# Projecting one batch's context inside the other batch's attention steps

**Profile.** How to read it: one execution, slowest core, us unless ns; L and a number is a source line. 1 busy time by engine, 2 the same in 40 slices (tenths; PEclk the granted TensorE clock), 3 DMA queues, 4 the chain that set the end, 5 groups by cost and what they waited for, 6 DMA issues and landing times.

```text
span 372.8 us, 9402 instructions
## 1 busy us (share of the span) xinstructions
PE 348.6 (93%) x3653; PEld 154.9 (42%) x3653; DVE 203.5 (55%) x511; ACT 233.8 (63%) x399; POOL 8.3 (2%) x25
## 2 busy tenths in 40 slices
PE   7989999779999999999998999879979999999994
PEld 7445555423222222222236647634433443354331
DVE  8899998964243234223355874775423543633341
ACT  3789999988999999999995673510312222132210
POOL 3500000000000000000000000000000000000000
PEclk9999999869999999999999999998989999999997
DMA  7612200000000000000006999940956899999920
GB/s 250 236 58 81 92 0 0 2 0 2 3 3 0 0 0 0 0 0 0 0 4 217 362 330 357 322 157 9 323 178 203 289 332 352 350 342 343 336 54 28
DMA packets 18110, 52.32 MB, mean 140 GB/s; under 512 B 1216, under 2 KB 4768, under 8 KB 18080
## 3 DMA queue, kind: packets, MB, share of 16 engines
q1 hardware_dynamic: 18080, 51.91, 42.1%
HBM read 72.19 MB, written 0.26 MB: 194 GB/s over the span
## 4 chain that ended last, share of the span: by engine, by line
PE 71%; DVE 19%; ACT 4%; issue 3%; DMA 2%; SPq 1%; ACTq 0%; DVEq 0%
PE proj L549 18%; PE scores L540 12%; PE proj L801 11%; PE turn L839 9%; PE av L854 4%; PE scores L749 3%; DVE arena L1143 3%; DVE arena L1151 2%; PE scores L816 2%; DVE rs_h L1131 2%; DVE rs_y L1137 2%; PE scores L495 2%; DMA arena<-ctxT_dram 2%; PE scores L626 2%; DVE arena L1167 2%
## 5 line engine op out<-in xcount | busy, mean ns | idle before, releaser
L981 ACT ACTIVATE arena<-scores 128x1024 f32<-128x1024 f32 x128 | 118.3, 1246 | 3.5 <-PE scores L540 3.5
L549 PE MATMUL proj<-arena 128*18 128x256 f32 x1024 | 81.4, 391 | 0.3 <-ACT arena L981 0.3
L540 PE MATMUL scores<-arena 64*128 64x256 f16 x512 | 51.3, 280 | 2.9 <-ACT arena L981 2.1
L472 PE MATMUL proj<-arena 128*128 128x512 f16 x192 | 45.7, 379 | 0.0
L1266 DVE TENSOR_SCALAR arena<-proj 128x256 f32 (+1 forms) x16 | 6.8, 425 | 67.9 <-PE proj L549 67.9
L801 PE MATMUL proj<-arena 128*32 128x352 f32 x448 | 41.1, 486 | 1.9 <-issue 1.9
L1059 ACT ACTIVATE arena<-turn 128x256 f16<-128x256 f32 x28 | 10.7, 383 | 47.1 <-PE turn L839 47.1
L540 PEld LDWEIGHTS scores<-arena 64*128 64x128 f16 x512 | 15.0, 95 | 59.1 <-ACT arena L981 49.3
L839 PE MATMUL turn<-arena 128*32 128x256 f32 (+1 forms) x448 | 33.7, 390 | 0.0
L1379 DVE COPY arena<-scores 128x256 f32<-128x256 f32 x32 | 13.6, 424 | 30.3 <-PE scores L817 30.3
L549 PEld LDWEIGHTS proj<-arena 128*18 128x18 f32 x1024 | 17.2, 96 | 28.4 <-issue 27.3
(11 more groups left out here) (235 smaller groups left out, 465.4 us busy)
## 6 DMA issues: line engine op xcount, KB each, us to landing
arena<-moe_w_dram SPq DMA_DIRECT2D x16, 1920.0 KB, 11.8
arena<-moe_w_dram SPq DMA_DIRECT2D x48, 608.0 KB
arena<-ctxT_dram SPq DMA_DIRECT2D x8, 512.0 KB, 4.1
arena<-moe_w_dram SPq DMA_DIRECT2D x16, 192.0 KB, 13.8
arena<-shared_w_dram SPq DMA_DIRECT2D x1, 960.0 KB, 5.1
arena<-wkv_dram SPq DMA_DIRECT2D x1, 512.0 KB, 3.5
wqk_sb<-wqk_dram SPq DMA_DIRECT2D x1, 512.0 KB, 7.2
xres<-x_dram SPq DMA_DIRECT2D x1, 256.0 KB, 2.7
```

The costliest lines, as they stand in the source:

```text
L472: last = nc.tensor.matmul(pj[c % 2][:, :], ctx_hl[:, slot, ch, at:at + P], wkv_hl[:, wh, kt, :], start=(kt == 0 and n == 0), stop=(kt == K ...
L540: last = nc.tensor.matmul(sc[cp % 2][:, at:at + 256], k_stage[rows, slot, c * P:(c + 1) * P], q_stage[rows, slot, 0:256], start=True, stop ...
L549: last = nc.tensor.matmul(pj[slot][32 * j:32 * j + 2 * VW, 0:2 * P], v_stage[:, slot, 2 * cp + half, two * 2 * VW:(two + 1) * 2 * VW], pro ...
L981: nc.scalar.activation(probs[:, cp % 4, :], sc[cp % 2][:, :], ACT.Exp, scale=XD ** -0.5 / QK_UP ** 2).then_inc(probs_ready, 1)
```

**Starting point.**

| | us |
|---|---|
| median of 3 runs (lowest, highest) | 376.37 (373.64, 380.56) |
| the profiled execution | 375.36 |
| its span | 372.8 |
| TensorE matmul busy | 348.6 |
| ScalarE busy | 233.8 |
| VectorE busy | 203.5 |
| exponentials, L981, 128 of them, busy | 118.3 |
| one eviction of a projection, three operations, L904, L905, L908, means | 0.405, 0.405, 0.417 |
| spacing of the three on ScalarE at 45 us (45.00, 45.28, 45.54, next operation 45.80) | 0.80 in all |
| first exponential starts, last one starts | 75.5, 196.2 |

**Computes.**

```python
# x: (2, 128, 256); context: (2, 2048, 256); 32 heads of 8
q = layernorm(x) @ Wq.T
k_raw, v_raw = context @ Wk.T, context @ Wv.T      # head by head, k and v interleaved
q, k = rmsnorm(q), rmsnorm(k)                      # over the 8 of each head
scores = einsum('bhnd,bhmd->bhnm', q, k) * 8 ** -0.5
x = x + einsum('bhnm,bhmd->bhnd', softmax(scores), v)
x = x + self_attention(layernorm(x))               # 16 heads of 16
x = x + moe(layernorm(x))                          # 64 experts, top 6, and 2 shared
```

**Change tried.** Batch 0's units now all come before batch 1's. Only batch 0's chunks are projected before attention. Batch 1's chunks are projected in halves of three matmuls between the attention steps 0 to 53, into the bank `av`; their evictions stand between exponentials. Their keys are normalised two chunks at a time, with the inverse root by a Newton iteration on VectorE instead of ScalarE's root, transposed in halves between later steps, and copied by VectorE. Group 3's keys are transposed in steps 1 to 4. The loops are written out, so keys and values are read where they lie and the staging copies go; queries are stored once, with the other half of the heads masked to zero. The expert loads wait for the last merge instead of the last attention unit.

```diff
-UNITS = [(0, 0), (0, 1)]
-for _g in range(NG - 2):
-    UNITS += [(1, _g), (0, _g + 2)]
-UNITS += [(1, NG - 2), (1, NG - 1)]
+UNITS = [(b, g) for b in range(B) for g in range(NG)]
+FIRST = CPB // GRP
+DUO = 2
+def project_step(c, kt):
+    return int((2 * (c - CPB) + kt) * 1.7)
+def turn_step(c):
+    if c < CPB:
+        return 1 + c - (CPB - GRP)
+    duo, second = divmod(c - CPB, DUO)
+    return project_step(CPB + DUO * duo + 1, 1) + 11 + 2 * second
+TAKE_KV_AT = {project_step(c, 1) + 1: c for c in range(CPB, CHUNKS)}
+NORM_AT = {project_step(CPB + DUO * duo + 1, 1) + 3: duo for duo in range(DUOS)}
+TAKE_KEYS_AT = {turn_step(c) + 2: c for c in range(CPB, CHUNKS)}
...
-            sp.wait_ge(av_ready, 2 * NG)
+            sp.wait_ge(merged, B)
...
+            def project_later(c, kt):
+                if kt == 0:
+                    if c % GRP == 0:
+                        pe.wait_ge(ctx_lo, c // GRP + 1)
+                    if c == CPB:
+                        pe.wait_ge(turn_free, CPB - GRP)
+                    else:
+                        pe.wait_ge(kv_taken, c)
+                project_half(av, c, kt)
...
+            def turn_keys_later(c, gs):
+                if gs[0] == 0:
+                    if c < CPB:
+                        pe.wait_ge(normed, FIRST)
+                    else:
+                        pe.wait_ge(normed, FIRST + (c - CPB) // DUO + 1)
+                    if c == CPB - GRP:
+                        pe.wait_ge(turn_free, CPB - GRP)
+                    else:
+                        pe.wait_ge(last_taken, c - (CPB - GRP))
+                turn_part(turn_bank[:, :].bitcast(F16), c, gs)
...
-            pe.wait_ge(kv_taken, CHUNKS)
+            pe.wait_ge(q_taken, B)
+            scores(0)
+            scores(1)
             pe.wait_ge(sums_cleared, 1)
...
+            for s in range(2 * NG * PAIRS):
+                pe.wait_ge(probs_ready, s + 1)
+                if s + 2 < 2 * NG * PAIRS:
+                    scores(s + 2)
+                weigh(s)
+                if s in TURN_AT_ONCE:
+                    turn_keys_later(TURN_AT_ONCE[s], range(NG))
+                if s in PROJECT_AT:
+                    project_later(*PROJECT_AT[s])
+                if s in TURN_AT:
+                    c, part = TURN_AT[s]
+                    turn_keys_later(c, range(part * NG // 2, (part + 1) * NG // 2))
+                if s == (NG + 2) * PAIRS:
+                    merge(0)
...
+                for odd in range(2):
+                    last = nc.scalar.activation(q_bd[:, :, b, odd * P:(odd + 1) * P], src, ACT.Copy,
+                                                scale=parity[:, odd:odd + 1])
...
+            for s in range(2 * NG * PAIRS):
+                act.wait_ge(scores_ready, s + 1)
+                nc.scalar.activation(probs[s % 4], sc[s % 2][:, :], ACT.Exp,
+                                     scale=XD ** -0.5 / QK_UP ** 2).then_inc(probs_ready, 1)
+                if s in TAKE_KV_AT:
+                    take_kv(TAKE_KV_AT[s])
...
+            def normalise_duo(duo):
+                dve.wait_ge(kv_taken, CPB + DUO * duo + DUO)
+                step.then(v.tensor_reduce(t_, sq.rearrange("p (h d) -> p h d", d=XD), AX, ALU.add))
+                step(v.tensor_scalar(x_, t_, 1.0 / XD, RMS_EPS, ALU.mult, ALU.add))
+                step.then(v.tensor_scalar(h_, t_, -0.5 / XD, -0.5 * RMS_EPS, ALU.mult, ALU.add))
+                step.then(v.tensor_scalar(t_.bitcast(U32), x_.bitcast(U32), 1, 0x7FFFFFFF,
+                                          ALU.logical_shift_right, ALU.bitwise_xor))
+                step.then(v.tensor_scalar(y_, t_, SEED, None, ALU.mult))
+                for _ in range(3):
+                    step.then(v.tensor_tensor(t_, y_, y_, ALU.mult))
+                    step.then(v.tensor_tensor(t_, t_, h_, ALU.mult))
+                    step.then(v.scalar_tensor_tensor(out=y_, in0=t_, scalar=1.5, in1=y_, op0=ALU.add, op1=ALU.mult))
...
+                dve.wait_ge(turned, CPB if duo < 2 else CPB + DUO * (duo - 1))
+                step.then(v.tensor_copy(to[:, :, 0:XD], n3))
+                step.then(v.tensor_tensor(to[:, :, XD:2 * XD], n3, to[:, :, 0:XD], ALU.subtract))
+                v.tensor_copy(to[:, :, 2 * XD:], to[:, :, 0:2 * XD]).then_inc(normed, 1)
...
+            def take_keys(c):
+                dve.wait_ge(turned, c + 1)
+                v.tensor_copy(kT[:, :, c * P:(c + 1) * P],
+                              turn_bank[:, :].bitcast(F16).rearrange("p (g n) -> p g n", g=NG)).then_inc(last_taken, 1)
...
+            for s in range((NG + 1) * PAIRS):
+                if s in SPLIT_AT:
+                    split_ctx(SPLIT_AT[s])
+                if s in NORM_AT:
+                    normalise_duo(NORM_AT[s])
+                if s in TAKE_KEYS_AT:
+                    take_keys(TAKE_KEYS_AT[s])
+                if s % PAIRS == 1 and s > PAIRS:
+                    take_av(s // PAIRS - 1)
```

More of the change, by code:

```diff
@@ L56 @@
 U32 = mybir.dt.uint32
-UNITS = [(0, 0), (0, 1)]
-for _g in range(NG - 2):
-    UNITS += [(1, _g), (0, _g + 2)]
-UNITS += [(1, NG - 2), (1, NG - 1)]
+UNITS = [(b, g) for b in range(B) for g in range(NG)]
+FIRST = CPB // GRP
+DUO = 2
+DUOS = CPB // DUO
+def project_step(c, kt):
[5 more added lines that the diff above has]
+    return project_step(CPB + DUO * duo + 1, 1) + 11 + 2 * second
+PROJECT_AT = {project_step(c, kt): (c, kt) for c in range(CPB, CHUNKS) for kt in range(KT)}
+assert len(PROJECT_AT) == CPB * KT
+TURN_AT = {turn_step(c) + part: (c, part) for c in range(CPB, CHUNKS) for part in range(2)}
+TURN_AT_ONCE = {turn_step(c): c for c in range(CPB - GRP, CPB)}
+TAKE_KV_AT = {project_step(c, 1) + 1: c for c in range(CPB, CHUNKS)}
+NORM_AT = {project_step(CPB + DUO * duo + 1, 1) + 3: duo for duo in range(DUOS)}
+TAKE_KEYS_AT = {turn_step(c) + 2: c for c in range(CPB, CHUNKS)}
+SPLIT_AT = {project_step(GRP * (grp - 1) - 1, 1) + 2: grp for grp in range(FIRST + 2, GROUPS)}
+assert len(TURN_AT) == 2 * CPB and max(TAKE_KEYS_AT) < 8 * NG + 5
 ROUTED = [("first", u) for u in range(QUAD)]
@@ L172, in perceiver @@
         eps_sb = sb("eps_sb", [P, 2])
+        parity = sb("parity", [P, 2])
         table_out = sb("table_out", [P, 5])
@@ L217, in perceiver @@
         room = carve(arena[:, 0:SCRATCH])
-        wq_sb = room(KT * D).rearrange("p (k n) -> p k n", k=KT)
-        wkv_sb = room(KT * 2 * D).rearrange("p (k n) -> p k n", k=KT)
         wkv_hl = room(KT * 2 * D).bitcast(F16).rearrange("p (two k n) -> p two k n", two=2, k=KT)
[L221 to L231, removed]
-        q_raw = h[:, :, :].rearrange("p b n -> p (b n)")
-        probs = room(4 * 1024).rearrange("p (u n) -> p u n", u=4)
+        q_bd = room(NG * B * P).bitcast(F16).rearrange("p (g b n) -> p g b n", g=NG, b=B)
+        av_room = room(NG * 2 * P)
+        probs_room = room(2 * 1024)
+        wq_sb = av_room[:, 0:KT * D].rearrange("p (k n) -> p k n", k=KT)
+        wkv_sb = av_room[:, KT * D:3 * KT * D].rearrange("p (k n) -> p k n", k=KT)
+        q32 = probs_room[:, 0:B * XH * 2 * XD].bitcast(F16).rearrange("p (h r) -> p h r", h=B * XH)
+        q_sq = probs_room[:, 1024:1024 + B * D]
+        q_raw = h[:, :, :].rearrange("p b n -> p (b n)")
+        k32_words = GRP * XH * 2 * XD
+        spare = arena[:, k32_at:k32_at + k32_words]
+        probs = [probs_room[:, 0:1024], probs_room[:, 1024:2048], spare[:, 0:1024], spare[:, 1024:2048]]
+        av_hl = [a.bitcast(F16).rearrange("p (u two n) -> p u two n", u=NG, two=2)
+                 for a in (av_room, arena[:, SCRATCH:SCRATCH + NG * 2 * P])]
         ring_at = [arena[:, SCRATCH + n * UNIT_W:SCRATCH + (n + 1) * UNIT_W] for n in range(RING)]
@@ L355, in _ @@
                 sp.dma_start(dst, src).then_inc(attn_in, 16)
[L356 to L360, removed]
+            for grp in range(2, GROUPS):
+                sp.wait_ge(ctx_lo, grp - 1)
+                load_ctx(grp % 2, grp)
             def load(slot, into, src_w):
@@ L460, in rows @@
                 return last
[L463 to L468, removed]
-                for kt in range(KT):
[L470 to L480, removed]
+            def project_half(bank, c, kt):
+                grp, at = c // GRP, c % GRP * P
+                for n, (ch, wh) in enumerate(HALVES):
+                    last = nc.tensor.matmul(bank[:, :], ctx_hl[:, grp % 2, ch, kt * GRP * P + at:kt * GRP * P + at + P],
+                                            wkv_hl[:, wh, kt, :], start=(kt == 0 and n == 0),
+                                            stop=(kt == KT - 1 and n == 2))
+                if kt == KT - 1:
+                    last.then_inc(kv_ready, 1)
@@ new lines, in turn_part, with turn_keys @@
+            def turn_part(dst, c, gs):
+                slot, at = c // GRP % 2, c % GRP * XH
+                if c >= CPB:
+                    slot, at = 1, (c - CPB) % (2 * DUO) * XH
+                for g in gs:
```

(205 more changed lines are left out.)

45 lines of the change are left out of this document (15 added, 30 removed).

**After the run.** Run time went up by 4.8%.

| | before | after |
|---|---|---|
| median, us (5 runs each) | 376.37 (372.72 to 380.56) | 392.69 (389.99 to 393.51) |
| ratio to before, 95% interval | | 1.048 (1.044 to 1.052) |
| span of the profiled execution | 372.8 | 387.9 |
| first exponential starts | 75.5 | 46.3 |
| last exponential starts | 196.2 | 213.5 |

Ratios compare executions in the usual state, not those at a lower granted clock, with executions of the kernel before from the same session (median 374.4 us beside the first four experiments, 376.2 us beside the last two), so they differ a little from quotients of the medians above.

What follows compares the result with a forecast made beforehand. The prediction took VectorE to set the pace before attention and TensorE to become the limit in the mixed attention steps. Its terms, -30 + 2 + 20 + 3 - 2 = -7 us, gave 369.5 us, range 361 to 380.

Steps and rivals of the forecast that it cites:

- The added TensorE work: In the 68 attention steps holding batch 1's projections and transposes, TensorE needs 82 us against ScalarE's 62: 20 us more.
- the waits: In the mixed attention steps, projections share one bank and transposes another, adding an estimated 3 us.
- The gain at the start: Before attention, only group 2's normalisation is awaited instead of group 6's, so the first exponential comes 29.95 us earlier.
- the masked queries: Before attention, they cost ScalarE two more copies, about 2 us.
- TensorE's cost of one attention step: In attention, TensorE alone needs about 0.77 us a step at full clock, where a step takes 0.91 us.
- The added matmuls: Between attention steps, each chunk adds six projection matmuls, about 1.30 us, and eight transposes; sixteen chunks take 28 us.
- The slower case that was named: In attention, VectorE's normalisation delays key copies; TensorE waits 2 us for each of eight pairs: about 384 us; slower, chance 0.16.
- Two small terms: Slow first attention steps that a warmer TensorE may avoid, 2 us less; expert weights after the merge, up to 1 us later.

Runs made afterwards that it cites:

- the first four experiments: Kernel before with half-column exponentials, 369.0 us; changed kernel without batch 1's work, 343.6 us; with fewer projection matmuls, 382.3 us; with eviction one exponential later, 385.0 us.
- the last two: Changed kernel with eviction one exponential later plus fewer batch 1 projection matmuls, 376.7 us; with that later eviction plus fewer ScalarE eviction operations, 383.9 us.

**Why the prediction was wrong.**

**The main cause.** The change put about 32 us of TensorE work into attention steps in which TensorE was already full, and the new hand-overs between engines added some 13 us of TensorE idle time. Together that is 45 us, more than the 29 us that the shorter start gave. With batch 1's projections, evictions, normalisation and transposes left out of the steps the kernel took 343.6 us against 392.7. With the exponentials of the kernel before computed for half their columns, its steps still took 0.88 us instead of 0.91: that is the room there was.

**Where the sum went wrong.** The forecast was 369.5 us and 392.7 came, 23 us more. The added TensorE work was to lengthen the stretch by 20 us and lengthened it by about 32; the waits were put at 3 us and were 13. These two terms are the miss; each of the others was off by about 3 us or less.

**The gain at the start was right.** Attention was to start 29.95 us earlier, because it no longer waits for batch 1's keys, less 2 us for the masked queries; its first exponential moved from 75.5 to 46.3 us, 29.2 us.

**The step that failed: TensorE's cost of one attention step, taken as 0.77 us.** The forecast took half of the 1.53 us between steps at a granted clock of 0.50, and so saw 0.14 us of room in every 0.91 us step. The changed kernel's chain shows a step's two parts, 0.32 us for the scores and 0.56 us for weights times values, 0.88 us together. The values' eight matmuls take 0.56 us at full clock and 0.99 us at half, the four score matmuls 0.32 and 0.54 (the rest of the 1.53 us). The low clock doubles neither time, so halving the slow step gave too little. Over 68 steps the error is 7.5 us. The trace of the kernel before already held the warning: TensorE was busy 49.71 of the 50 us from 100 to 150 us, and the chain that ended last lay 90% on its matmuls from 110 to 200 us (L549 the values, L540 the scores):

```profile
by line: PE proj L549 55.2%; PE scores L540 34.8%; ACT arena L981 5.0%; issue 1.8%; PE turn L578 1.0%; PE scores L495 1.0%; DVE arena L1266 0.5%; DVE arena L1267 0.5%; PE av L578 0.3%; ACTq L986 0.0%; ACTq L980 0.0%
...
127.47 0.56 PE proj L549 x8
```

ScalarE was busy throughout as well. Both were true: the two engines were level.

**The added matmuls were under-sized.** A projection matmul was taken as 0.22 us, from six in a row in 1.30 us; three take 0.75 to 0.77 in the changed kernel's chain, 0.25 each, so 96 of them are 24 us and not 21. A half transpose is 0.22 to 0.38 us there, against the 0.23 assumed. The Trainium skill, "TensorE: Matmul & The Clock Gate", section "Back-to-back issue gap", gives about 216 ns as the isolated gap for 512 columns at full clock, and 131 ns for a sustained stream of weight loads and matmuls. Six in a row took 217 ns each in the kernel before and the threes of this mixture 250 ns each, so here the first figure is met at best and the second never; the measurement decides.

**The waits were named but under-sized, at 3 us.** They were 13: TensorE was idle for 14.5 us in the 103.6 us of the mixed stretch, against 1.3 us in as many steps before. One reason was the place of the eviction. In ScalarE's queue it stood directly behind an exponential that was over before the projection was done, so ScalarE stood 26.2 us and the following exponentials came late. With the eviction moved one exponential later, the two halves of a projection in neighbouring steps and the work behind them shifted by at most one step, the kernel took 385.0 us: 8 us came back (with some 5 us of uncertainty), and TensorE's idle time fell from 14.5 to 6.5 us. By the trace, what was left is 3.5 us for the very first exponential and 5.1 us for VectorE's key copies (waits are listed a little longer than the idle time that they leave). No run took VectorE's normalisation out, so that share is read from the trace and not shown by an experiment.

**What of the loss is work and what is waiting.** Removing two of every three projection matmuls gave 11 us alone (382.3 us) and 8.5 us on top of the later eviction (376.7 us), where 64 matmuls at 0.25 us are 16. In the first of these runs TensorE was busy for 49.2 of 60 us where it had been for 54.3, and its waits rose from 15.7 to 19.0 us, so some of the saving became waiting. Which engine's wait takes up the saving was not isolated. With the later eviction in place, dropping two of the three ScalarE operations of each eviction moved the time by 1 us (383.9 us), so there ScalarE's load was not the limit.

**The slower case that was named** had VectorE's normalisation hold TensorE for 2 us at each of eight pairs of chunks, 16 us, and gave 384 us (on top of 369.5 that is 385.5). Only a small part of it happened: before 140 us TensorE waited 0.9 us for VectorE's key copies, once. One wait of 2.6 us came later, for a key copy behind the normalisation of the last pair:

```profile
PE turn L516 <- DVE arena L1294: 2.6, 1, 2.6
```

That row is from the waits of the changed kernel between 140 and 174 us.

**Two small terms.** The first steps were to be 2 us cheaper on a TensorE at a higher clock. The low level came all the same: before, the granted clock was 0.50 from 76 to 80 us and 0.61 from 80 to 82; after, 0.62 from 48 to 50 us and 0.52 from 50 to 52. The matmuls at the low level spanned 4.6 us before and 3.6 us after, so at most about 1 us of the 2 can have come. The later start of the expert weights was to cost up to 1 us; the part after attention became 2.2 us shorter instead, and no run here shows why.

**What to carry to other kernels.**

Before work is moved into a stage, measure how much room each engine has there: halve the load of the engine that seems to be the limit and see how far the pitch falls. Here that one run would have shown 0.03 us of room per step, against half a microsecond of new matmuls. And an eviction put into an in-order queue belongs where its input will already be there, or everything behind it waits as well; here one exponential later was worth 8 us. Then look at the next engine: TensorE's waits for exponentials nearly went, and those for VectorE's key copies grew from 3.5 to 5.1 us.

**What the runs showed that was not expected.**

At a granted clock of 0.50 the eight float32 matmuls of a step took 0.99 us, at 1.00 they took 0.56, a factor of 1.77. A weight load that waits for another engine does not prove that the matmul side has room: in the kernel before, score weight loads waited 49.3 us for exponentials (105 times), while the step could shrink by only 0.03 us. The line is from the list of those who waited for the exponentials:

```profile
PEld scores L540: 49.3, 105
```
